# Loading the value weights one pair later in the planes' queue, and a second pair of planes, in an eight-core attention, state-space and expert kernel

**Trace summary.** How to read it: one execution, slowest core, us unless ns; L and a number is a source line. 1 busy time by engine, 2 the same in 40 slices (tenths; PEclk the granted TensorE clock), 3 DMA queues, 4 the chain that set the end, 5 groups by cost and what they waited for, 6 DMA issues and landing times.

```text
span 172.3 us, 3163 instructions; the slowest of 8 cores (170.3 to 172.3 us)
## 1 busy us (share of the span) xinstructions
PE 157.1 (91%) x1116; PEld 125.9 (73%) x1116; DVE 115.0 (67%) x364; ACT 107.1 (62%) x174; POOL 66.8 (39%) x78
## 2 busy tenths in 40 slices
PE   5999999989999999599989986895999998999991
PEld 5867888958888768477867855573899897986550
DVE  0599997578597988558879766696242555754641
ACT  2376899763976875667389746946374720775620
POOL 2104992899000078009205900961091351141000
PEclk9999999999999999969999999999699999999999
DMA  5897899999089996999899779919605960000000
GB/s 134 223 309 200 270 308 315 332 221 165 20 160 175 229 209 116 222 178 211 134 202 220 116 177 195 177 27 242 134 2 177 344 211 4 0 0 4 0 4 8
DMA packets 51924, 27.47 MB, mean 159 GB/s; under 512 B 47172, under 2 KB 48196, under 8 KB 51524
## 3 DMA queue, kind: packets, MB, share of 16 engines
q1 hardware_dynamic: 51732, 26.94, 71.6%
q10 hardware_dynamic: 176, 0.33, 0.6%
HBM read 15.69 MB, written 0.03 MB: 91 GB/s over the span
## 4 chain that ended last, share of the span: by engine, by line
PE 33%; issue 28%; POOL 23%; DVE 5%; ACT 4%; DMA 4%; SPq 1%; POOLq 0%; DVEq 0%
POOL wvo_lo L401 6%; POOL yacc L412 5%; POOL wvo_hi L399 4%; PE tr_ps L571 3%; POOL outT_lo L405 3%; POOL planes L439 3%; PE sc_ps L584 2%; DMA pt<-planes 2%; PE sc_ps L550 2%; DMA x_sb<-in_x 2%; PE misc_ps L532 2%; PE sc_ps L554 2%; PE sc_ps L551 2%; PE sc_ps L962 2%; PE sc_ps L848 2%
## 5 line engine op out<-in xcount | busy, mean ns | idle before, releaser
L1263 DVE CUSTOM_DVE_ANT_0 probs<-sc_ps,pen 128x512 f32<-128x512 f32 x63 | 42.0, 685 | 5.3 <-issue 5.2
L1007 ACT ACTIVATE probs<-probs,nmax 128x2048 f32<-128x2048 f32 x16 | 32.2, 2010 | 10.6 <-DVE nmax L1268 10.3
L1282 DVE SCALAR_TENSOR_TENSOR planes<-probs,planes 128x1024 f16<-128x1024 f32 x20 | 27.0, 1348 | 9.3 <-ACT planes L998 6.1
L550 PE MATMUL sc_ps<-ctxT_hi,qk_hi 128*128 128x512 f32 x63 | 29.3, 465 | 0.0
L998 ACT ACTIVATE planes<-probs 128x1024 f16<-128x1024 f32 x20 | 21.0, 1057 | 10.9 <-DMA pt<-planes 10.0
L1274 DVE TENSOR_TENSOR pt<-tr_ps,pt 128x512 fp32r<-128x512 f32 x24 | 16.4, 688 | 15.8 <-ACT pt L986 15.7
L405 POOL TENSOR_TENSOR outT_lo<-outT,outT_hi 128x256 fp32r<-128x256 f32 x7 | 6.2, 880 | 50.6 <-ACT outT_hi L1022 50.6
L554 PE MATMUL sc_ps<-ctxT_hi,qk_lo 128*128 128x512 f32 x63 | 25.2, 400 | 0.2 <-DVE qk_lo L1252 0.2
L551 PE MATMUL sc_ps<-ctxT_lo,qk_hi 128*128 128x512 f32 x63 | 25.1, 399 | 0.0
L986 ACT CAST pt<-tr_ps 128x512 fp32r<-128x512 f32 x24 | 13.7, 591 | 11.6 <-PE tr_ps L571 11.3
L412 POOL TENSOR_TENSOR yacc<-yacc,y_new 128x256 f32<-128x256 f32 x14 | 13.2, 945 | 11.1 <-ACT y_new L1038 10.6
(11 more groups left out here) (268 smaller groups left out, 336.0 us busy)
## 6 DMA issues: line engine op xcount, KB each, us to landing
w_sb<-in_w SPq DMA_DIRECT2D x1, 3072.0 KB, 11.7
w_sb<-in_w SPq DMA_DIRECT2D x1, 2992.0 KB, 20.9
wqk_sb<-in_wqk SPq DMA_DIRECT2D x7, 320.0 KB, 5.1
wvo_sb<-in_wvo SPq DMA_DIRECT2D x7, 320.0 KB, 3.9
win<-in_win_t SPq DMA_DIRECT2D x1, 1288.0 KB, 12.8
ctxT_raw<-in_ctx_t SPq DMA_DIRECT2D x4, 256.0 KB, 7.2
pt<-planes SPq DMA_TRANSPOSE x40, 3.6
wout<-in_wout_t SPq DMA_DIRECT2D x1, 512.0 KB, 8.1
```

The source lines that it names most:

```text
L550: nc.tensor.matmul(score_bank(n, j), qk_hi[:, buf, cols], ctxT_hi[:, js], start=True, stop=False)
L1007: nc.scalar.activation(probs[:, n % 2], probs[:, n % 2], ACT.Exp, bias=nmax[:, n % 2:n % 2 + 1], scale=1.0, accum_out=zsum[:, n:n + 1]).th ...
L1263: nc.vector.tensor_tensor_reduce(probs[:, n % 2, js], score_bank(n, j), pen[:, js], SCALE, -3e38, ALU.add, ALU.max, mx[:, n % 2, j:j + 1]) ...
L1282: nc.vector.scalar_tensor_tensor(out=planes[:, 1, half_of(half)], in0=probs[:, m % 2, half_of(half)], scalar=RAISE, in1=planes[:, 0, half_ ...
```

**Starting point.**

| | us |
|---|---|
| median of 3 runs | 175.18 |
| lowest and highest of them | 174.72, 181.64 |
| the profiled execution, device time | 174.14 |
| span of its slowest core (core 3) in the profile | 172.3 |
| spans of all cores | 170.3 to 172.3 |

**Reference program.**

```python
q = (layernorm(x) @ Wq)            # 16 heads of 128
k, v = context @ Wk, context @ Wv  # 8 heads of 128, each used by two query heads
scores = q @ k.T / sqrt(128)       # 128 x 2048 for each head
attn = softmax(where(mask, scores, -inf))
x = x + (attn @ v).reshape(128, 16 * 128) @ Wo
# then x = x + state_space(layernorm(x)); x = x + experts(layernorm(x))
```

**Modification.** It has two parts. First, SP's `load_wvo` moves: behind the first unit of pair `i`, from pair 3 on, it loads the weights of pair `i - 1` in place of those of pair `i`, behind the first unit of pair 2 it loads nothing, and the weights of pair 6 are loaded behind the last transpose. Second, a new tile `planes_1` of the size of `planes` holds the planes of units 7, 9 and 11, the second units of pairs 3 to 5. It lies in memory that `pt[1]` uses for pairs 1 and 7, so ACT's first write to it waits for the sums of pair 1. From unit 7 to unit 12 the writers of a unit wait for the transposes of the unit before the last (`last_in`); unit 13 writes `planes` and waits for those of unit 12. The semaphores of the transposes are doubled, one set for each unit of a pair, and the counts waited for follow (`landed`). The number of transposes, loads and engine instructions stays the same.

```diff
--- before.py
+++ after.py
@@ -116,6 +116,7 @@
         pt = [a_sb("pt0", [P, ST, BANK], F32R)]
         with ExitStack() as staging:
             ctx_raw = sbuf_in(staging)("ctx_raw", [P, ST, P])
+            planes_1 = sbuf_in(staging)("planes_1", [P, 2, S], F16)
             mask_u8 = sbuf_in(staging)("mask_u8", [ST, P], U8)
             bias16 = sbuf_in(staging)("bias16", [ST, P], BF16)
             pick16 = sbuf_in(staging)("pick16", [ST, ST], BF16)
@@ -240,7 +241,7 @@
         ctx16_hi, ctx16_lo, unscale_ok = sem("ctx16_hi"), sem("ctx16_lo"), sem("unscale_ok")
         c16_in = [sem(f"c16_in{z}") for z in range(2)]
         plane_hi, plane_lo = sem("plane_hi"), sem("plane_lo")
-        plane_in = [[sem(f"plane_in{half}_{z}") for z in range(2)] for half in range(2)]
+        plane_in = [[[sem(f"plane_in{u}_{half}_{z}") for z in range(2)] for half in range(2)] for u in range(2)]
         pick_ok, bias_ok, pen_ps = sem("pick_ok"), sem("bias_ok"), sem("pen_ps")
         pen_ok = [sem(f"pen_ok{j}") for j in range(NB)]
         wvo_high, wvo_split = sem("wvo_high"), sem("wvo_split")
@@ -291,6 +292,15 @@
 
         def by_pe(m):
             return m if m < 2 * FIRST else m - len(DMA_UNITS)
+
+        def plane_of(m):
+            return planes_1 if m % 2 and 2 * FIRST + 1 < m < 2 * END - 1 else planes
+
+        def last_in(m):
+            return m - (2 if 2 * FIRST + 2 < m < 2 * END - 1 else 1)
+
+        def landed(m):
+            return 16 * (m // 2 - FIRST + 1)
 
         def half_of(half):
             return slice(half * HALF, (half + 1) * HALF)
@@ -345,7 +355,7 @@
                 if h == 0 and half == 0 and z == 0:
                     sp.wait_ge(pv, 1 if i < FIRST + 2 else i - 1)
                 cs = slice(half * ST // 2, (half + 1) * ST // 2)
-                sp.dma_start_transpose(pt16[:, i % 2, cs, z, h], planes[:, z, half_of(half)]).then_inc(plane_in[half][z], 16)
+                sp.dma_start_transpose(pt16[:, i % 2, cs, z, h], plane_of(n)[:, z, half_of(half)]).then_inc(plane_in[h][half][z], 16)
 
             load_wvo(1)
             load_wqk(3)
@@ -358,10 +368,11 @@
                     for z in range(2):
                         turn_plane(n, half, z)
                 i, h = divmod(n, 2)
-                if h == 0:
-                    load_wvo(i)
+                if h == 0 and i > FIRST:
+                    load_wvo(i - 1)
                 elif h == 1 and i + 3 <= LAST:
                     load_wqk(i + 3)
+            load_wvo(LAST - 1)
             sp.wait_ge(qk_ps, LAST)
             sp.dma_start(wqk_sb[:, (LAST - 1) % 2, 0:2 * D], wvo[LAST][:, P:]).then_inc(wo_in, 16)
 
@@ -467,7 +478,7 @@
             pool.wait_ge(ahead_exp, 2)
             for half in range(2):
                 for z in range(2):
-                    pool.wait_ge(plane_in[half][z], 16 * len(DMA_UNITS))
+                    pool.wait_ge(plane_in[0][half][z], landed(2 * END - 2))
             pool.tensor_tensor(a_upto[:], a_rate[:].unsqueeze(2).broadcast_to([P, NH, OWN]),
                                upto.unsqueeze(1).broadcast_to([P, NH, OWN]), ALU.mult).then_inc(a_upto_ok, 1)
 
@@ -600,8 +611,9 @@
                     if s == FIRST:
                         pe.wait_ge(turned_lo, 4 * (2 * FIRST))
                 if t % (ST // 2) == 0:
-                    for z in range(2):
-                        pe.wait_ge(plane_in[t // (ST // 2)][z], 16 * (2 * (s - FIRST) + 2))
+                    for u in range(2):
+                        for z in range(2):
+                            pe.wait_ge(plane_in[u][t // (ST // 2)][z], landed(2 * s))
                 dst = pv_bank(s)[:, 0:2 * P]
                 high, low = (pt16[:, s % 2, t, z].rearrange("p h t -> p (h t)") for z in range(2))
                 nc.tensor.matmul(dst, c16[:, 0, t], high, start=(t == 0), stop=False)
@@ -992,10 +1004,13 @@
                     for z in range(2):
                         act.wait_ge(c16_in[z], 16)
                 if m > 2 * FIRST:
-                    act.wait_ge(plane_in[half][0], 16 * (m - 2 * FIRST))
-                    act.wait_ge(plane_lo, 2 * (m - 2 * FIRST - 1) + half + 1)
+                    old = last_in(m)
+                    act.wait_ge(plane_in[old % 2][half][0], landed(old))
+                    act.wait_ge(plane_lo, 2 * (old - 2 * FIRST) + half + 1)
+                if m == 2 * FIRST + 3 and half == 0:
+                    act.wait_ge(pv, FIRST)
                 act.wait_ge(exps, m + 1)
-                nc.scalar.activation(planes[:, 0, half_of(half)], probs[:, m % 2, half_of(half)], ACT.Copy, scale=RAISE).then_inc(plane_hi, 1)
+                nc.scalar.activation(plane_of(m)[:, 0, half_of(half)], probs[:, m % 2, half_of(half)], ACT.Copy, scale=RAISE).then_inc(plane_hi, 1)
 
             def bound_ctx(j):
 
@@ -1155,7 +1170,7 @@
             high_v(LAST - 1)
             for half in range(2):
                 for z in range(2):
-                    act.wait_ge(plane_in[half][z], 16 * len(DMA_UNITS))
+                    act.wait_ge(plane_in[0][half][z], landed(2 * END - 2))
             act.wait_ge(wvo_fold_ps, 1)
             nc.scalar.copy(wvo_last[:], sc_ps[:, 2]).then_inc(wvo_fold_ok, 1)
             high_probs(NU - 1, 2)
@@ -1278,9 +1293,10 @@
 
                 dve.wait_ge(plane_hi, 2 * (m - 2 * FIRST) + half + 1)
                 if m > 2 * FIRST:
-                    dve.wait_ge(plane_in[half][1], 16 * (m - 2 * FIRST))
-                nc.vector.scalar_tensor_tensor(out=planes[:, 1, half_of(half)], in0=probs[:, m % 2, half_of(half)], scalar=RAISE,
-                                               in1=planes[:, 0, half_of(half)], op0=ALU.mult, op1=ALU.subtract).then_inc(plane_lo, 1)
+                    old = last_in(m)
+                    dve.wait_ge(plane_in[old % 2][half][1], landed(old))
+                nc.vector.scalar_tensor_tensor(out=plane_of(m)[:, 1, half_of(half)], in0=probs[:, m % 2, half_of(half)], scalar=RAISE,
+                                               in1=plane_of(m)[:, 0, half_of(half)], op0=ALU.mult, op1=ALU.subtract).then_inc(plane_lo, 1)
 
             def scale_context():
 
@@ -1423,7 +1439,7 @@
             nc.vector.tensor_scalar(not_upto[:], upto, -1.0, -MASKED, ALU.add, ALU.mult).then_inc(not_upto_ok, 1)
             for half in range(2):
                 for z in range(2):
-                    dve.wait_ge(plane_in[half][z], 16 * len(DMA_UNITS))
+                    dve.wait_ge(plane_in[0][half][z], landed(2 * END - 2))
             dve.wait_ge(y_ok, 2 * LAST + 1)
             nc.vector.scalar_tensor_tensor(out=base[:], in0=yacc[:], scalar=any_valid[:], in1=x_sb[:],
                                            op0=ALU.mult, op1=ALU.add).then_inc(base_ok, 1)
```

**Forecast.** PE was taken as bound, waiting for transposes queued behind SP's load_wvo. Slowest core 2: 172.2 - (7.1 - 0.9) = 166.0, plus 1.8 us around the span gives 167.8 us, range 164.0 to 172.0.

**After the run.** Run time went down by 3.8%.

The changed kernel took 169.89 us (median of 4 runs, 167.43 to 177.09), the kernel before 175.13 us in the same comparison (174.72 to 181.64). The ratio is 0.9615, with a 95% interval of 0.9499 to 0.9730: faster. The forecast was 167.8 us in a range of 164.0 to 172.0. The profiled execution took 167.43 us, with a span of 165.6 us on its slowest core, core 2.

The account below looks back on a forecast made before the run.

Parts of the forecast that it names:

- The bound and the mechanism: SP's queue: stands 22.3 us in load_wvo for POOL's split, holding transposes behind it; PE waits 7.1 us for them.
- The PE wait that is left: PE's first sums of pairs 3 to 6: 0.9 of 7.1 us of waits left, bounds 0 and 2.1.
- a load and four transposes went in 6.69 us: SP's issuing around unit 6, 59.11 to 65.80: taken as SP's next limit, two being 13.4 us a pair.
- SP just keeps up: SP's issuing against PE's work in the attention pairs: both have a period of about 13.4 us.
- The slowest core's span: Core 2: 172.2 - (7.1 - 0.9) = 166.0 us; core 3 was put at 162.7.
- The low end of the range: Core 2 without any waits, POOL's 2.4 us included, and half a microsecond for a better start: 164.0 us.
- The second planes: planes_1 for second units: lets SP find the next unit ready; alone it would bring little.
- POOL's chain: Load, split, low sum: over a microsecond left, cost nothing; rival that it takes over, 1.5 us a pair, 173.8, chance 0.10.
- The DMA engines as a bound: Rival: queue 95.0% busy from 59 to 125 us cannot pass 100%, so only 3.3 us won, 170.8, chance 0.10.
- The clock: Core 3: 3.4 us lost in two half-rate stretches, counted as won; rival that dips stay or spread, 171.2, chance 0.06.
- DVE against POOL: Low planes beside POOL's splits: up to 1.36 us a meeting, costed at nothing; slower rival 180.1, chance 0.05.
- The median: Whole kernel: one more microsecond could belong to the median (175.18) than to the executed profile (174.14).

Follow-up runs that it names:

- the small loads: Changed kernel with later weight loads cut to 64 of 640 columns; mean span of cores 0, 1, 4, 5 163.5 us, against 172.0 for the kernel before.
- group 1: Kernel before, each part alone, weight loads issued by ACT, and both parts; mean span of cores 0, 1, 4, 5 171.5 us before, 163.9 with both.
- both parts again: The changed kernel itself rerun against the kernel before; mean span of cores 0, 1, 4, 5 163.9 against 171.5 us, device time 175.11 against 177.75.
- third run of the changed kernel: The changed kernel itself, unaltered, measured again against the kernel before: 170.35 against 177.47 us device time.
- The run with the split held back: Changed kernel with value and query weight loads swapped, POOL's split waiting for DVE's first half low plane; mean span 165.5 us, 164.4 without that wait.
- group 3: Kernel before, two loads swapped, swapped with split held back, and the changed kernel; device times 177.47, 169.65, 170.95 and 170.35 us.
- group 2: Kernel before and four variants placing or cutting the weight loads differently; mean span of cores 0, 1, 4, 5 172.0 us before, 163.5 to 179.5 for variants.

**Why the prediction was right or wrong, point by point.**

**The bound and the mechanism: shown.** PE's waits come from SP, and SP's from the load that waited for POOL. Moving the load alone brings 6.5 of 7.6 us. One reading in it was wrong: 10.2 of the 22.3 us that SP was said to stand in `load_wvo` belong to the first load, before the attention's transposes, and did not move behind the last transpose, as was forecast, but stayed where they were (8.6 us). No term of the sum rested on the 22.3.

**The PE wait that is left: mis-sized.** The term was 0.9 us with 2.1 as its upper bound; core 2 has 3.4. The step that failed is "a load and four transposes went in 6.69 us", from which "SP just keeps up" followed. That is one row, of core 3, and the shortest of eight: in the same profile of the kernel before, the same load and four transposes (unit 6) take 6.7 to 6.9 us on cores 0, 1, 3 and 7 and 7.8 to 7.9 on cores 2, 4, 5 and 6. On core 2, whose span the forecast gives, they take 7.9 us:

```profile
60.47 7.24 SPq L348 DMA_TRANSPOSE pt<-planes  x4
```

In the changed kernel core 2 has 7.1 to 8.0 us in the early pairs, more than the 7.0 that the prediction named as a sign of being wrong. The bytes of the loads are part of that, as the small loads show; what else stretches single issues stays open. The other step in it, one value for all cores, failed too: the waits on the eight cores are 0.2, 0.2, 1.2, 1.4, 1.5, 2.1, 2.8 and 3.4, the mean 1.6, and the slowest core is the one with the most.

**The slowest core's span: right, by two errors that cancel.** 166.0 was forecast, 165.6 measured. 2.5 us too much wait was left (3.4 for 0.9), against 2.4 us of waits for `outT_lo` which the sum left standing and which went. The low end of the range alone took those off. That the two nearly cancel is luck. The remaining 0.5 us is not assigned.

**The second planes: wrong in size.** "Alone it would bring little, as ACT and DVE are not the bound": it brought 2.8 us. ACT's wait for transposes was read as idle time off the path, but ACT's high sum stands behind it, and the load that blocks SP is released through POOL from there. ACT's waits did go from 10.0 to 0.9 us, as forecast.

**POOL's chain: right, with the slack about as thin as worked out.** On core 2 three of the four low sums of pairs 2 to 5 follow their splits with no idle time, one has 1.5 us of it, and PE doesn't wait for them. Moving the load one unit later makes it wait 13.9 us. The price of that rival was put at 1.5 us a pair for a delay of little more than the slack; with a whole unit's delay it is 3.5 us.

**The DMA engines as a bound: wrong in its form, right in a part.** The rival took 100% of the queue's share as a limit. It is passed. From 59 to 115 us, before (core 3) and then in the changed kernel (packets, MB, share):

```profile
q1 hardware_dynamic: 31538, 9.58, 98.2%
```

```profile
q1 hardware_dynamic: 35248, 10.79, 108.8%
```

The 95.0% of the earlier trace rows is for 59 to 125 us; over that stretch, which in the changed kernel reaches past the last transposes, its share is 98.0%. Yet bytes do stand in the way, for about 1 us, as the small loads show.

**The clock: right for core 3.** 3.4 us of its gain were put down to two stretches at 1.2 GHz. They are gone (0.980 to 1.000) and its span fell by 8.4 us where 9.6 were forecast, with 2.1 us of waits left. The clock has a share in the experiments too. On cores 0, 1, 4 and 5 of group 1 the mean clock rose from 0.986 to 0.999; worked out as the forecast did (171.5 x 0.014 less 163.9 x 0.001), an estimate from these figures, that is 2.2 of the 7.6 us, beside 4.7 us less waiting for the planes (6.3 in the profile before, 1.6 in both parts again, the means of these cores).

**DVE against POOL: no cost forecast, and whether there is one stays open.** Who pays is decided by a tenth of a microsecond. In the third run of the changed kernel, core 0, then in the profile after, core 2, each with DVE and POOL in the same slot:

```profile
72.21 1.54 POOL L412 TENSOR_TENSOR wvo_lo<-wvo_sb,wvo_hi 128x640 fp32r<-128x640 f32 x1
72.30 2.53 DVE L1298 SCALAR_TENSOR_TENSOR planes<-probs,planes 128x1024 f16<-128x1024 f32 x1 [0.95 <-ACT planes L1013]
```

```profile
73.07 1.23 DVE L1298 SCALAR_TENSOR_TENSOR planes<-probs,planes 128x1024 f16<-128x1024 f32 x1 [0.95 <-ACT planes L1013]
73.16 2.57 POOL L412 TENSOR_TENSOR wvo_lo<-wvo_sb,wvo_hi 128x640 fp32r<-128x640 f32 x1
```

In the first DVE starts 0.09 us behind POOL and takes 1.3 us more; in the second POOL is the one behind and takes 1.0 us more. The Trainium skill, "SBUF — State Buffer", section "Who interferes with whom", says that of a VectorE instruction with two SBUF inputs and a GpSimd one the second to start waits for the whole of the first; both rows agree. Low planes of over 2 us, of which the prediction said that they would show it wrong if they came in every pair, do not come at all on core 2 of the profile after and three times on core 5. The run with the split held back was to price a meeting, but it moved the meeting to the other half of the plane, so no run shows the cost.

**The median.** It lies 2.1 us over the forecast and 2.5 over the profiled run. Single runs of the changed kernel are 167.4 to 170.7 us here, the one at 177.09 apart, and 169.1 to 171.3 in group 3; before they were 174.7 to 175.2 in the first, with one at 181.64. The profiled execution of group 3 has 2.1 to 4.2 us of waits on every core and a stretch at 1.2 GHz on core 1, so waits and clock are a likely source of the spread; which core sets the time in each run was not traced. The forecast allowed one microsecond for the median.

**What to carry to other kernels.**

When an issue queue is blocked by an instruction that nobody needs yet, first ask what its release depends on, and follow that back until it ends or closes on itself. Idle time of an engine that is not the bound may be a link of such a ring, as ACT's 10 us of waiting seem to be here. When a queue becomes the next limit, read its time from the rows of every core, as one core's row may be the shortest of eight, and count the slowest core's waits, not the average one's. And before a total of waits is taken for the price of a block, split it by time: 10.2 of 22.3 us here lay in another stage.

**What the hardware showed that was not expected.**

- The issue of a transpose by SP is not of one length. Behind a load the second one mostly grows with the bytes of the load: 1.2 to 1.6 us behind 32 KB (cores 0 and 1), 1.5 to 2.5 behind 320 KB (cores 1 and 2), 3.15 and 3.41 behind two of 320 KB (core 1), while the first, from unit 7 on, goes in 1.22 to 1.24 on these cores. Single issues are long for no reason found: 3.22 us on core 2 of the kernel before, 2.30 on core 1 with small loads.
- The time that the packets of the one queue took, as a share of 16 engines' span, was 108.8% from 59 to 115 us, where it had been 98.2%, so a share near 100% is no proof of a full DMA system.
- Four cores had a lower mean granted clock through whole groups of runs, in every kernel: cores 6 and 7 0.87 to 0.91 in group 1, cores 2 and 3 0.86 to 0.94 in group 2. At 0.81 within the attention PE was busy in all of 60 us (core 7), and the change brought 1.7 us to cores 6 and 7 in place of 7.6.
